# Three norms that add y to x, written as a pipeline by batch, with the sum of the experts' choices moved into the second

**Profile.** How to read it: one execution, slowest core, us unless ns; L and a number is a source line. 1 busy time by engine, 2 the same in 40 slices (tenths; PEclk the granted TensorE clock), 3 DMA queues, 4 the chain that set the end, 5 groups by cost and what they waited for, 6 DMA issues and landing times. The chain is left out here.

```text
span 1653.0 us, 35686 instructions
## 1 busy us (share of the span) xinstructions
PE 1251.9 (76%) x13401; PEld 901.9 (55%) x13401; DVE 958.9 (58%) x2422; ACT 816.5 (49%) x1631; POOL 630.5 (38%) x546
## 2 busy tenths in 40 slices
PE   1699999999999999999851587995046667634992
PEld 1467677777677677677640365874024444412561
DVE  4566556565556665656627463442757777774336
ACT  6665555555555555555513452432355555535331
POOL 2443344443444532233313372324334444445301
PEclk9999999999999999999985698998556655655996
DMA  5311012210000000000004172223100000000001
GB/s 173 107 66 58 20 66 69 69 65 18 9 11 14 14 5 5 5 2 5 5 28 139 45 230 65 79 77 126 61 1 1 0 0 0 0 23 19 20 0 51
DMA packets 38534, 72.35 MB, mean 44 GB/s; under 512 B 7549, under 2 KB 30719, under 8 KB 37504
## 3 DMA queue, kind: packets, MB, share of 16 engines
q1 hardware_dynamic: 34992, 62.05, 11.9%
q0 software_dynamic: 3408, 8.46, 1.4%
HBM read 57.84 MB, written 31.80 MB: 54 GB/s over the span
## 5 line engine op out<-in xcount | busy, mean ns | idle before, releaser
L1504 ACT ACTIVATE a_ms<-a_mem 128x516 f32<-128x516 f32 x112 | 67.4, 601 | 271.6 <-PE a_mem L1392 271.6
L1240 PE MATMUL a_pj<-xt,a_w 128*128 128x512 f16 x768 | 191.1, 386 | 12.7 <-DVE a_w L1543 8.5
L1619 DVE RECIPROCAL a_rdk<-a_numk 128x2 f32<-128x2 f32 x112 | 19.0, 170 | 189.8 <-PE a_numk L1377 189.2
L1240 PEld LDWEIGHTS a_pj<-xt,a_w 128*128 128x128 f16 x768 | 65.8, 99 | 95.8 <-issue 23.9
L1210 POOL TENSOR_TENSOR a_sm<-a_sm,a_red 128x512 f32<-128x512 f32 x32 | 33.4, 1043 | 208.4 <-DVE a_red L1574 208.4
L1555 DVE SCALAR_TENSOR_TENSOR a_sg<-a_x,a_ee 128x512 f32<-128x512 f32 x128 | 100.4, 784 | 7.3 <-ACT a_ee L1470 6.8
L1205 POOL TENSOR_TENSOR a_vs<-a_v,a_vs 128x512 f16<-128x512 f32 x64 | 73.7, 1162 | 74.5 <-ACT a_v L1476 74.4
L1918 POOL TENSOR_TENSOR a_sds<-a_sd,a_sds 128x512 f16<-128x512 f32 x51 | 66.2, 1324 | 89.2 <-ACT a_sds L1890 89.2
L306 PE MATMUL n_pt<-ident,n_hi 128*128 128x128 f16 x96 | 12.4, 310 | 114.7 <-ACT n_hi L250 114.7
L1277 PE MATMUL a_pj<-a_w,xt 128*64 128x256 f16 x1536 | 95.7, 274 | 0.9 <-ACT a_x L1468 0.9
L1225 POOL TENSOR_TENSOR a_at<-a_at,a_am 128x512 f32<-128x512 f32 x64 | 81.5, 1274 | 37.6 <-DVE a_at L1593 29.0
(11 more groups left out here) (269 smaller groups left out, 3424.0 us busy)
## 6 DMA issues: line engine op xcount, KB each, us to landing
x_by_expert<-blank SPq DMA_DIRECT2D x8, 2210.0 KB, 9.6
f_wst<-w_ffn SPq DMA_DIRECT2D x18, 341.0 KB, 4.2
f_wst<-w_ffn SPq DMA_DIRECT2D x15, 384.0 KB, 3.6
f_xg<-x_by_expert SPq DMA_DIRECT2D x39, 130.0 KB, 2.1
a_wst<-w_attn SPq DMA_DIRECT2D x24, 192.0 KB, 2.4
x_first<-x_turned SPq DMA_DIRECT2D x4, 512.0 KB, 5.6
a_at<-wo_attn SPq DMA_DIRECT2D x1, 2048.0 KB, 14.3
y_attn<-a_yst SPq DMA_DIRECT2D x128, 16.0 KB, 1.5
```

The source lines that it names most:

```text
L1240: last = pe.matmul(out, wa(i), xa(j), start=start and n == 0, stop=stop and n == 2, skip_group_check=True)
L1504: act.activation(ms[:, :, :, 0:DH + 1], mem[:, :, :, 0:DH + 1], ACT.Copy).then_inc(m["ms_r"], 1)
```

**Old kernel.**

| what | value |
|---|---|
| median of 3 runs | 1652.96 us (1651.46 to 1656.44) |
| the profiled execution: time, span | 1654.73 us, 1653.0 us |
| busy: TensorE, VectorE, ScalarE, GpSimd | 76%, 58%, 49%, 38% of the span |
| n1: first transfer issued, last copy to `xt` ends | 863.8, 919.0 us |
| choices: first load issued, last add ends | 1143.8, 1162.1 us |
| n2: first instruction, last copy to `xt` ends | 1167.3, 1212.7 us |
| n3: first instruction, last copy to `xt` ends | 1466.5, 1511.9 us |

**Reference program.**

```
def _layernorm(x, axis=-1, eps=1e-05):
    m = jnp.mean(x, axis=axis, keepdims=True)
    v = jnp.var(x, axis=axis, keepdims=True)
    return (x - m) / jnp.sqrt(v + eps)

# each sublayer:  y = sublayer(_layernorm(x));  x = x + _layernorm(y)
# the expert sublayer ends with: shared + sum over a token's two choices of gate * expert output
```

**Patch.** A new function, `join_phase`, takes the place of `norm_phase` for n1, n2 and n3. Every step, the statistics of y too, is now written batch by batch, each engine with its own fixed order and without a loop; n1 waits for the transfers of each batch by itself, and the float32 rows and the two float16 parts have two buffers each. The adds of the two choices leave the phase of the experts. In n2 their loads are the first that its SyncE issues, and GpSimd and VectorE add them to y one batch at a time ahead of that batch's statistics. The last norm keeps `norm_phase`.

```diff
--- before.py
+++ after.py
@@ -307,6 +307,204 @@
...
+def join_phase(nc, name, ident, x, y, xt, load_x=None, load_y=None, rows=None, early=None, chosen=None):
...
+        xh = ph.sb("xh", [P, 2, TPB, D])
+        if rows is None:
+            hilo = ph.sb("hilo", [P, 2, 2, TPB, D], F16)
+        if chosen is not None:
+            zt = ph.sb("zt", [P, 2, TILES, D])
+            z_in = [[ph.sem(f"z_in{r}_{b}") for b in range(B)] for r in range(2)]
...
+            @block.sync
+            def _(sp):
+                for b in range(B):
+                    for dram, dst, sem in ((load_y, y, y_in), (load_x, x, x_in)):
+                        if dram is not None:
+                            src = dram.rearrange("b (t p) d -> p b t d", p=P)
+                            sp.dma_start(some(dst, b), src[:, b]).then_inc(sem[b], 16)
+                    if chosen is not None:
+                        src = chosen.rearrange("(r b t p) d -> p r b t d", r=2, b=B, p=P)
+                        for r in range(2):
+                            sp.dma_start(some(zt[:, r], b), src[:, r, b]).then_inc(z_in[r][b], 16)
+                if early is not None:
+                    early(sp)
+
+            @block.vector
+            def _(v):
+                def y_statistics(b):
+                    if load_y is not None:
+                        v.wait_ge(y_in[b], 16)
+                    if chosen is not None:
+                        v.wait_ge(z_in[1][b], 16)
+                        v.wait_ge(m["z0_done"], b + 1)
+                        v.tensor_tensor(some(y, b), some(y, b), some(zt[:, 1], b), ALU.add).then_inc(m["z1_done"], 1)
+                        v.wait_ge(m["z1_done"], b + 1)
+                    for t in range(b * TPB, b * TPB + TPB):
+                        last = v.bn_stats(stats[:, 0, t, :].unsqueeze(1), y[:, t:t + 1, :])
+                    last.then_inc(m["y_stat"], 1)
+                    v.wait_ge(m["y_stat"], b + 1)
+                    for t in range(b * TPB, b * TPB + TPB):
+                        last = v.bn_aggr(mv[:, 0, t, :], stats[:, 0, t, :])
+                    last.then_inc(m["y_var"], 1)
+
+                def scale_shift(b, i, of):
+                    v.wait_ge(m[of + "_std"], b + 1)
+                    v.reciprocal(some(rstd[:, i], b), some(std[:, i], b)).then_inc(m[of + "_rstd"], 1)
+                    v.wait_ge(m[of + "_rstd"], b + 1)
+                    v.scalar_tensor_tensor(some(shift[:, i], b), some(mv[:, i], b)[:, :, 0], -1.0, some(rstd[:, i], b),
+                                           ALU.mult, ALU.mult).then_inc(m[of + "_shift"], 1)
+
+                def join(b):
+                    v.wait_ge(m["moved"], b + 1)
+                    for t in range(b * TPB, b * TPB + TPB):
+                        last = v.scalar_tensor_tensor(x[:, t, :], y[:, t, :], rstd[:, 0, t:t + 1], x[:, t, :], ALU.mult,
+                                                      ALU.add)
+                    last.then_inc(m["joined"], 1)
+                    v.wait_ge(m["joined"], b + 1)
+                    for t in range(b * TPB, b * TPB + TPB):
+                        last = v.bn_stats(stats[:, 1, t, :].unsqueeze(1), x[:, t:t + 1, :])
+                    last.then_inc(m["x_stat"], 1)
+                    v.wait_ge(m["x_stat"], b + 1)
+                    for t in range(b * TPB, b * TPB + TPB):
+                        last = v.bn_aggr(mv[:, 1, t, :], stats[:, 1, t, :])
+                    last.then_inc(m["x_var"], 1)
+
+                def low_out(b):
+                    v.wait_ge(m["turned"], b * 2 + 2)
+                    v.tensor_copy(xt[:, 1, :, b * S:(b + 1) * S], pt[1][:]).then_inc(m["tlo_out"], 1)
+
+                v.memset(eps[:], LN_EPS).then_inc(m["eps_r"], 1)
+                y_statistics(0)
+                y_statistics(1)
+                scale_shift(0, 0, "y")
+                y_statistics(2)
+                scale_shift(1, 0, "y")
+                join(0)
+                y_statistics(3)
+                scale_shift(2, 0, "y")
+                scale_shift(0, 1, "x")
+                scale_shift(3, 0, "y")
+                join(1)
+                scale_shift(1, 1, "x")
+                join(2)
+                scale_shift(2, 1, "x")
+                low_out(0)
+                join(3)
+                scale_shift(3, 1, "x")
+                low_out(1)
+                low_out(2)
+                low_out(3)
+
+            @block.scalar
+            def _(act):
+                def deviation(b, i, of):
+                    act.wait_ge(m[of + "_var"], b + 1)
+                    act.activation(some(std[:, i], b), some(mv[:, i], b)[:, :, 1], ACT.Sqrt,
+                                   bias=eps[:]).then_inc(m[of + "_std"], 1)
+
+                def normalise(b):
+                    act.wait_ge(m["x_shift"], b + 1)
+                    if b >= 2:
+                        act.wait_ge(m["lo_ready"], b - 1)
+                        act.wait_ge(m["turned"], (b - 1) * 2)
+                    for dst in (xh[:, b % 2], part_of(0, b)):
+                        for t in range(TPB):
+                            i = b * TPB + t
+                            last = act.activation(dst[:, t], x[:, i, :], ACT.Identity, bias=shift[:, 1, i:i + 1],
+                                                  scale=rstd[:, 1, i:i + 1])
+                    last.then_inc(m["hi_ready"], 1)
+
+                def high_out(b):
+                    act.wait_ge(m["turned"], b * 2 + 1)
+                    act.activation(xt[:, 0, :, b * S:(b + 1) * S], pt[0][:], ACT.Copy).then_inc(m["thi_out"], 1)
+
+                act.preload_act_table(ACT.Sqrt)
+                act.wait_ge(m["eps_r"], 1)
+                deviation(0, 0, "y")
+                deviation(1, 0, "y")
+                deviation(2, 0, "y")
+                deviation(0, 1, "x")
+                deviation(3, 0, "y")
+                normalise(0)
+                deviation(1, 1, "x")
+                normalise(1)
+                high_out(0)
+                deviation(2, 1, "x")
+                normalise(2)
+                high_out(1)
+                deviation(3, 1, "x")
+                normalise(3)
+                high_out(2)
+                high_out(3)
+
+            @block.gpsimd
+            def _(pool):
+                def first_choice(b):
+                    if chosen is not None:
+                        pool.wait_ge(z_in[0][b], 16)
+                        pool.tensor_tensor(some(y, b), some(y, b), some(zt[:, 0], b), ALU.add).then_inc(m["z0_done"], 1)
+
+                def move(b):
+                    pool.wait_ge(m["y_shift"], b + 1)
+                    if load_x is not None:
+                        pool.wait_ge(x_in[b], 16)
+                    pool.tensor_tensor(some(x, b), some(x, b), bcast(some(shift[:, 0], b).unsqueeze(2), P, TPB, D),
+                                       ALU.add).then_inc(m["moved"], 1)
+
+                def low(b):
+                    pool.wait_ge(m["hi_ready"], b + 1)
+                    if b >= 2 and rows is None:
+                        pool.wait_ge(m["turned"], (b - 1) * 2)
+                    pool.tensor_tensor(part_of(1, b), xh[:, b % 2], part_of(0, b), ALU.subtract).then_inc(m["lo_ready"], 1)
+
+                first_choice(0)
+                first_choice(1)
+                move(0)
+                first_choice(2)
+                move(1)
+                first_choice(3)
+                move(2)
+                move(3)
+                for b in range(B):
+                    low(b)
+
+            @block.tensor
+            def _(pe):
+                for b in range(B):
+                    for part, (ready, out) in enumerate((("hi_ready", "thi_out"), ("lo_ready", "tlo_out"))):
+                        pe.wait_ge(m[ready], b + 1)
+                        if b:
+                            pe.wait_ge(m[out], b)
+                        for kc in range(KC):
+                            for t in range(TPB):
+                                last = pe.transpose(pt[part][:, kc, t * P:(t + 1) * P],
+                                                    part_of(part, b)[:, t, kc * P:(kc + 1) * P], ident[:])
+                        last.then_inc(m["turned"], 1)
 
 
 def ffn_phase(nc, name, w_dram, xt, y, ht_n, ident, norm, scales):
@@ -616,21 +814,13 @@
 
         m = {n: ph.sem(n) for n in (
             "w_hi w_lov w_lop w_sc c_set wr_hi wr_lo r_logits r_sub r_exp r_own r_hot r_rank r_idx0 r_idx1"
-            " r_blocks r_meta1 scat0 scat1 scat2 scat3 uv_full sil_r t_full h_ready hh_r hl_r y_full y_out tx_full xb_r z_add0"
-            " z_add1").split()}
+            " r_blocks r_meta1 scat0 scat1 scat2 scat3 uv_full sil_r t_full h_ready hh_r hl_r y_full y_out tx_full xb_r").split()}
         x_in = [ph.sem(f"x_in{i}") for i in range(NX)]
-        z_in = [[ph.sem(f"z_in{r}_{b}") for b in range(B)] for r in range(2)]
         z_done = [ph.sem(f"z_done{i}") for i in range(3)]
```

(55 more changed lines are left out.)

**Effect.** The edit saved 0.78% of the run time.

| | before | after |
|---|---|---|
| median of 4 runs | 1653.61 us (1651.46 to 1656.44) | 1640.17 us (1639.24 to 1643.67) |
| ratio, 95% interval | | 0.9922 (0.9900 to 0.9943) |
| the profiled execution: time, span | 1654.73, 1653.0 us | 1643.67, 1641.8 us |

What follows compares the result with a forecast made beforehand. Each norm was taken as a VectorE, GpSimd and ScalarE chain standing wholly in the span. Savings of 6 (n1), 2 (n3) and 2 (n2) sum to 10 us off 1653: 1643 us, range 1636 to 1650.

Steps and rivals of the forecast that it cites:

- n1: 6 us less: In n1, statistics start by batch, not when every y has landed; first normalise near 886 for 891.9, 6 us less.
- n3: 2 us in all: In n3, one GpSimd shift beside the first sum, not three; first normalise about 16 us in for 17.5; 2 us saved.
- the loop's end: In n3, with the loop gone, each batch takes 0.2 us less; part of the 2 us in all.
- n2: most of the 18 us comes back as waits, and 2 us are left: In n2, adds wait behind GpSimd's shift; first normalise 34 us in, end near 1211 for 1212.7, 2 us left.
- the chain to the first normalise sets the norm's start: In each norm, the chain to the first normalise sets its start; behind it a batch takes 6.3 to 6.7 us, unchanged.
- The strongest way to slower: On each norm's path one more VectorE sum, held by GpSimd, takes 6.6 us for 1.7: 15 us added, 1658; slower 0.04.

**Why the prediction was right.**

**The main cause.** n1, n3 and n2 with its adds are shorter by 6.8, 3.5 and 1.3 us in the traces, 11.6 of the measured 13.4 us. The largest single piece is one wait in n1: VectorE no longer stands until y has landed for all batches ahead of the second batch's statistics. With that wait alone put back, n1 took 54.5 us for 49.2 and the kernel 1645.6 us for 1640.2.

**"n1: 6 us less" was right.** It was worked out from the transfers' landing by batch, with the first normalise near 22 us into n1; it came at 21.4 us, and n1 went from 56.0 to 49.2 us, in the kernel with n1 alone changed as well (49.3). 5.3 of the 6.8 us are the wait; the other 1.6 are the order.

**"n3: 2 us in all" was too small a term; it is 3.5.** The mechanism was right: one of GpSimd's shifts beside the first sum and not three (3.3 us for 6.6), and batches at 6.3 us without the loop. The sizes were off: the first normalise was put at about 16 us and came at 15.0, and the loop's end was put at 0.2 us a batch, where the three steps from the first to the last normalise went from 19.7 us (1503.61 - 1483.94) to 18.9, 0.27 a step. Behind the last normalise 0.2 us more were gained. No run took out the loop alone; in n1, which had no loop before either, the three steps took 19.0 us and then 18.9.

**"n2: most of the 18 us comes back as waits, and 2 us are left" was right; 1.3 are left.** 17.9 us left the end of the experts' phase (25.7 to 7.8 us from the last scatter to n2), and n2 grew by 16.6 (46.3 to 62.9); its first normalise was put at 34 us and came at 35.0. What the sum didn't separate is which half of the change earned it. With all three norms as pipelines and the adds left in the experts' phase, the stretch from the last scatter to the end of n2 took 68.75 us, against 70.7 with the adds moved: the pipeline gives 3.3, and moving the adds costs 2.0 of it. That cost comes from GpSimd's order: with its choice adds for the third and fourth batch put ahead of its shifts for the first and second, n2 took 60.0 us for 62.9 and the stretch 67.9, less than without the move.

**That the chain to the first normalise sets the norm's start, and with it its length, is not a rule.** It held for this change, since the batches behind came as closely as before. With VectorE's shift of the first sum put ahead of y's shift for the third batch, the first normalise came 2.0 us earlier in n3, the second 1.7 us later, and the norm was 1.7 us longer, since GpSimd's low part of the first batch, set off earlier, ran beside the second batch's sum and that took 5.2 us for 3.3. What sets the end is the last batch that is held up on its way, here the second; behind it the batches come every 6.3 us.

**The strongest way to slower didn't come.** It had one more sum per norm held from 1.7 to 6.6 us by GpSimd. The new order held two sums in each norm: in n1 and n3 to 3.3 us each, and in n2 the first to 5.4 (1165.0 to 1170.4) and the second to 3.3; that is inside the lengths above.

**The sum.** 10 us were forecast, 11.6 are in the norms by the traces, and 13.4 were measured with an interval of 9.4 to 16.5. The 1.8 us between lie within that interval and are not settled; no step of the forecast had them. The stretch of the experts' phase up to its last scatter took 220.5 to 222.7 us in the four profiled kernels that have the adds at its end, and 218.9 to 220.3 in the four that don't; the difference lies mostly in the stretch of GpSimd's 32 scatters of tokens (first to last issue 44.1 to 45.9 us against 42.9 to 44.0). No run isolates it, and the first 864 us, which are the same in all, wander by 3.6 us too.

**What to carry to other kernels.**

A wait for the last of several transfers is worth looking for wherever the work is by batch: here one such wait was 5.3 us, more than the new order gave in any one norm (1.6 us in n1, 3.5 in n3). Work moved from a phase's end into the next phase's pipeline saves only what it doesn't then make the pipeline wait for: compare the stretch from the last event before to the end of both (here 72.0 before, 68.75 with the pipeline and no move, 70.7 with the move, 67.9 with the move and GpSimd's adds first), not the phase it leaves. And when two engines hold each other, an earlier first output is no gain by itself, as it also sets off the work behind it earlier; look at the start of the second and later ones.

**What the runs showed of the hardware.**

An add of GpSimd over 128x1024 holds VectorE's instructions that read two tiles, small ones too: the shift over 128x4 took 0.16 us alone and 1.87 us when it was issued 0.04 us behind the add's start, and with nothing but the order turned, it took 0.16 us again and the next such shift, now 0.04 us behind the add's start, 1.87. An add of VectorE over 128x1024 took 3.40 us for 1.23 beside GpSimd's, and it works the other way too, with GpSimd's shift at 2.82 us for 1.89 when VectorE's add had started 0.16 us ahead of it. VectorE's batch statistics, which read one tile, took the same 1.4 us beside GpSimd's add (1462.55 in n3) as without. The Trainium skill, "SBUF — State Buffer", section "Who interferes with whom", states that a VectorE instruction with two inputs in on-chip memory (SBUF) contends with a GpSimd instruction that reads it, that the shared ports are an exclusive lock and the order of issue decides who blocks, and that a VectorE instruction with a single such input, outside its modes that use two ports, doesn't contend. The traces here agree: the shift over 128x4 that was issued second ended with GpSimd's add, GpSimd's shift that was issued second was the one to lose time, and the statistics lost none.

The end of the experts' phase costs 7.8 us from the issue of the last scatter to the next phase's first instruction when nothing else is in it, in all four kernels without the adds (7.84, 7.84, 7.84 and 7.85 us). So moving the adds out took away 17.9 us and left that.
